# Three steps of the second latent stage inside the tail of the multi-query stage, and eight numbered banks for all stages

**Trace summary.** The page is one execution under the profiler, slowest core; times in us unless marked ns, Lnnn a source line. Parts: engine busy times, 40 slices in busy tenths (PEclk is TensorE's granted clock), DMA queues, the critical chain, the costliest instruction groups (busy, mean ns, idle before and its releaser), DMA issues.

```text
span 1141.5 us, 28746 instructions
## 1 busy us (share of the span) xinstructions
PE 1091.4 (96%) x9615; PEld 744.4 (65%) x9615; DVE 794.7 (70%) x2362; ACT 682.2 (60%) x1893; POOL 636.1 (56%) x1206
## 2 busy tenths in 40 slices
PE   8999999999999998999999999999999999999995
PEld 4566677676557755777777776556676767655774
DVE  3778888887434437888888887367888888743443
ACT  4257777776612216888888888126777777661221
POOL 6568988986625550122222222557898898662554
PEclk9989999999999999999999999999999999999998
DMA  5433553342055621000000000042343234206461
GB/s 158 104 106 96 162 155 77 91 106 69 31 218 176 216 78 45 1 2 0 0 1 0 0 2 1 20 93 48 70 106 101 75 90 106 70 30 218 145 231 63
DMA packets 54156, 95.91 MB, mean 84 GB/s; under 512 B 5966, under 2 KB 38170, under 8 KB 54032
## 3 DMA queue, kind: packets, MB, share of 16 engines
q1 hardware_dynamic: 47120, 77.27, 24.8%
q0 software_dynamic: 6912, 17.06, 4.0%
HBM read 36.23 MB, written 25.03 MB: 54 GB/s over the span
## 4 chain that ended last, share of the span: by engine, by line
PE 72%; DVE 13%; issue 6%; ACT 4%; POOL 2%; DMA 2%; SPq 0%; ACTq 0%; DVEq 0%; POOLq 0%
PE mla_mxp L875 6%; PE moe_yp L1220 6%; PE moe_hp L1211 6%; PE mla_ov L897 6%; DVE mla_mx L672 6%; PE mqa_ptp L1631 6%; PE mla_mxp L863 5%; PE mla_st L906 4%; PE mqa_ov L1646 4%; PE mla_st L851 4%; PE mqa_s L1615 3%; PE mla_misc L788 3%; PE mqa_misc L1671 3%; ACT mqa_pr L1444 2%; PE mla_mxp L906 2%
## 5 line engine op out<-in xcount | busy, mean ns | idle before, releaser
L511 ACT ACTIVATE mla_pr<-mla_st 128x512 f32<-128x512 f32 x384 | 208.2, 594 | 123.4 <-PE mla_st L851 123.1
L672 DVE TENSOR_REDUCE mla_mx<-mla_mxp 128x2 f32<-128x512 f32 (+1 forms) x384 | 246.4, 682 | 44.3 <-PE mla_mxp L875 40.4
L439 POOL TENSOR_SCALAR_AFFINE_SELECT mla_pr<-mla_pr 128x256 f32<-128x256 f32 (+1 forms) x384 | 179.5, 486 | 59.7 <-ACT mla_pr L511 54.3
L1444 ACT ACTIVATE mqa_pr<-mqa_s,mqa_nmax 128x256 f32<-128x256 f32 x256 | 118.2, 484 | 0.6
L863 PE MATMUL mla_mxp<-neg,ident_bf 128*128 128x256 bf16 (+1 forms) x384 | 100.6, 313 | 15.6 <-DVE mla_mx L672 14.4
L875 PE MATMUL mla_mxp<-stack 60*128 60x256 f32 (+1 forms) x1024 | 107.5, 309 | 0.0
L875 PEld LDWEIGHTS mla_mxp<-stack 60*128 60x128 f32 x1024 | 72.0, 187 | 44.9 <-issue 34.7
L1147 DVE TENSOR_SCALAR moe_h<-moe_hp,moe_w 128x512 f32<-128x512 f32 x44 | 32.9, 748 | 98.1 <-PE moe_hp L1211 98.1
L1451 ACT ACTIVATE mqa_pt<-mqa_ptp 128x512 f32<-128x512 f32 x128 | 78.1, 610 | 36.8 <-PE mqa_ptp L1631 35.7
L897 PE MATMUL mla_ov<-mla_pr,va 128*32 128x256 f32 (+1 forms) x2048 | 97.8, 332 | 1.8 <-POOL mla_pr L439 1.7
L851 PE MATMUL mla_st<-stack 62*128 62x256 f32 (+1 forms) x1024 | 92.4, 279 | 1.5 <-ACT mla_pr L511 1.5
(11 more groups left out here) (203 smaller groups left out, 2354.0 us busy)
## 6 DMA issues: line engine op xcount, KB each, us to landing
stack<-mla_parts SPq DMA_DIRECT2D x128, 256.0 KB, 4.5
moe_rows<-sorted_rows SPq DMA_DIRECT2D x20, 784.0 KB, 4.5
moe_w<-in_experts SPq DMA_DIRECT2D x22, 578.0 KB, 5.9
sorted_rows<-spare SPq DMA_DIRECT2D x8, 784.0 KB, 3.9
X<-middle SPq DMA_DIRECT2D x3, 512.0 KB, 6.3
moe_rows<-sorted_rows SPq DMA_DIRECT2D x2, 528.0 KB, 4.4
sorted_rows<-mla_rows,mla_pos POOLq DMA_INDIRECT x64, 2.7
middle<-moe_o,moe_ids POOLq DMA_INDIRECT x44, 2.8
```

The lines of the kernel that those rows point to most:

```text
L439: ins = pool.affine_select(out=view, in_=view, compare_op=ALU.is_ge, fill=0.0, base=0, pattern=[[0, heads], [1, P]], channel_multiplier=-1)
L511: act.activation(pr[:, 2 * v + half, :], st[half][:, :], ACT.Exp, scale=MSCALE)\
L672: dve.tensor_reduce(mx[b % 2][:, t, half * HH + h:half * HH + h + heads], heads_of(mxp[half], v), AX.X, ALU.max, negate=True).then_inc(S.m ...
L1444: ins = act.activation(pr[:, h % PR4, t, :], sp_[p % 2][m][:, t * SEQ:(t + 1) * SEQ], ACT.Exp, bias=nmax[:, h, t:t + 1], accum_out=sums[:, ...
```

**Old kernel.**

- median of 3 runs: 1145.36 us (1141.36 to 1145.46)
- the profiled execution's own time: 1143.27 us
- its span in the profile: 1141.5 us
- mean granted clock of TensorE: 0.992 of full speed
- busy: PE / DVE / ACT / POOL: 1091.4 / 794.7 / 682.2 / 636.1 us
- chain that ended last, by engine: PE 72%, DVE 13%, issue 6%, ACT 4%

**Reference program.**

```python
def ffn(x):                                  # latent attention, then experts
    x = x + mla_attention(rmsnorm(x), ...)   # 16 heads of 8, keys and values from a 64-wide latent
    return x + moe(rmsnorm(x), ...)          # 4 experts, the best one for each token
def attn(x):                                 # 8 query heads of 64, one key/value head
    xn = layer_norm(x)
    q, k, v = xn @ Wq, *split(xn @ Wkv)
    return layer_norm(softmax(q @ k.T * scale) @ v @ Wo)
x = x + 0.5 * ffn(layernorm(x))
x = x + attn(layernorm(x))
x = x + 0.5 * ffn(layernorm(x))
```

**Modification.** The programs of the latent stage are split into `start`, `slot(i, s)` and `end`, so that single slots can be issued from elsewhere. The multi-query stage's last iterations 15, 16 and 17 call `run_ahead` at the end of each of their four parts: step -4 is issued in part 3 of iteration 15, step -3 in parts 0 and 1 of iteration 16 and step -2 in its parts 2 and 3. The second latent stage itself then begins at step -1 on all engines but SyncE, whose program is issued whole as before. The filler of the second stage before step -1 is dropped (the 38 at its start, and that of `BUSY_FILL` in steps -3 and -2). All stages take their PSUM tiles from eight shared banks. The latent stage's early buffers are allocated ahead of the multi-query stage's, the rest behind them.

```diff
+AHEAD = {(NB - 1, 3): ((-4, 0, SLOTS),), (NB, 0): ((-3, 0, 3),), (NB, 1): ((-3, 3, SLOTS),), (NB, 2): ((-2, 0, 3),),
+         (NB, 3): ((-2, 3, SLOTS),)}
+REST = -1
-BUSY_START, BUSY_BETWEEN, BUSY_LOAD, BUSY_SLOT = 10, 38, 42, 2
+BUSY_START, BUSY_LOAD, BUSY_SLOT = 10, 42, 2
...
-        mxp = [pb(f"mxp{n}") for n in range(2)]
-        st = [pb(f"st{n}") for n in range(2)]
-        ov = pb("ov")
-        banks = [pb(f"misc{n}") for n in range(MISC_BANKS)]
+        banks = T.banks[0:MISC_BANKS]
+        mxp, st, ov = T.banks[3:5], T.banks[5:7], T.banks[7]
...
-            else:
-                keep_busy(st[0], BUSY_BETWEEN)
-            for i in steps:
-                for s in range(SLOTS):
...
+            def slot(i, s):
+
+                for kind, off in TURNS[s]:
...
                     if ok(i + off):
-                            if i <= 0:
+                        if i <= 0 and (L or i >= REST):
+                            keep_busy(st[0], BUSY_FILL.get(kind, 0) if i < -1 else BUSY_FIRST.get(kind, 0) if kind == "max_t" or i < 0 else 0)
...
+def run_phase(block, programs, steps):
+    @block.sync
+    def _(sp):
+        program = programs.sync(sp)
+        program.start()
+        program.run(range(FIRST_STEP, LAST_STEP))
+        program.end()
...
+    @block.tensor
+    def _(pe):
+        program = programs.tensor(pe)
+        program.start()
+        program.run(steps)
+        program.end()
...
-        xp = [pb(f"xp{n}") for n in range(2)]
-        hp = [pb(f"hp{q}") for q in range(HC)]
-        yp = [pb(f"yp{n}") for n in range(2)]
+        xp, hp, yp = T.banks[0:2], T.banks[2:6], T.banks[6:8]
...
+def run_ahead(program, i, j):
+
+    if is_int(i):
+        for step, first, end in AHEAD.get((i, j), ()):
+            for s in range(first, end):
+                program.slot(step, s)
...
-        sp_ = [[pb(f"s{n}{m}") for m in range(2)] for n in range(2)]
-        ptp = pb("ptp")
-        ovp = pb("ov")
-        qp = pb("q")
-        misc = pb("misc")
+        sp_ = [T.banks[2 * n:2 * n + 2] for n in range(2)]
+        ptp, ovp, qp, misc = T.banks[4:8]
...
                     if j >= 2 and ok(i - 1):
                         output(i - 1, j - 2, 1 - par)
+                    run_ahead(program, i, j)
+            program = following.tensor(pe)
             run(pe, iteration)
...
+            phase = mla_phase(nc, T, mla, 0, L=L, A=A)
+            for programs in phase:
+                pass
+            run_phase(block, programs, range(FIRST_STEP, LAST_STEP))
             moe_phase(nc, block, T, moe, 0, T.middle, mla.sorted)
-            mqa_phase(nc, block, T, mqa, moe.stored)
-            mla_phase(nc, block, T, mla, NB, moved=mqa.x)
+            phase = mla_phase(nc, T, mla, NB, moved=mqa.x)
+            mqa_phase(nc, block, T, mqa, moe.stored, next(phase))
+            for programs in phase:
+                pass
+            run_phase(block, programs, range(REST, LAST_STEP))
```

More of the change, by code:

```diff
@@ L250, in __init__, with nothing, run, mla_phase @@
         self.sorted = [sem(f"mla_sorted{n}") for n in range(2)]
-def mla_phase(nc, block, T, S, base, moved=None, L=None, A=None):
+def nothing():
+    pass
+class Program:
+    def __init__(self, start, slot, end):
+        self.start, self.slot, self.end = start, slot, end
+    def run(self, steps):
+        for i in steps:
+            for s in range(SLOTS):
+                self.slot(i, s)
+def mla_phase(nc, T, S, base, moved=None, L=None, A=None):
     tiles = ExitStack()
@@ L259, in sb @@
             return tiles.enter_context(nc.sbuf_tensor(f"mla{base}_{name}", shape, dt))
-        def pb(name):
-            return tiles.enter_context(nc.psum_tensor(f"mla{base}_{name}", [P, 512], F32))
         st6 = sb("st6", [P, KT, 6])
@@ L281, in mla_phase @@
         parts = [sb(f"parts{n}", [P, 4, SEQ], F32R) for n in range(2)]
[L282 to L289, removed]
-        lshift = sb("lshift", [P, KT])
[L291 to L306, removed]
+        lshift = sb("lshift", [P, KT])
         va = T.va
-        mxp = [pb(f"mxp{n}") for n in range(2)]
-        st = [pb(f"st{n}") for n in range(2)]
-        ov = pb("ov")
-        banks = [pb(f"misc{n}") for n in range(MISC_BANKS)]
+        banks = T.banks[0:MISC_BANKS]
+        mxp, st, ov = T.banks[3:5], T.banks[5:7], T.banks[7]
         misc = {kind: banks[BANK[kind]] for kind, _ in TURN_ORDER}
@@ L349, in scattered, with sync_program @@
             return ((b + base) // 2 + 1) * KT * 16
-        steps = range(FIRST_STEP, LAST_STEP)
-        @block.sync
-        def _(sp):
+        def sync_program(sp):
             def max_rows(b):
@@ L384, in spare_rows, with start @@
                     .then_inc(L.spare_rows, 16)
-            if L:
-                load_inputs(sp, T, A, L)
-            for i in steps:
+            def start():
+                if L:
+                    load_inputs(sp, T, A, L)
+            def slot(i, s):
+                if s:
+                    return
                 if ok(i):
@@ L394, in _, with gpsimd_program @@
                     stack(i + 2)
-        @block.gpsimd
-        def _(pool):
+            return Program(start, slot, nothing)
+        def gpsimd_program(pool):
             def scale_factors(b):
@@ L501, in _, with start, slot @@
-        @block.scalar
-        def _(act):
+            def start():
+                if L:
+                    make_constants(pool, T, L)
+                pool.wait_ge(T.made, 1)
+            def slot(i, s):
+                if L and i == FIRST_STEP and s == SLOTS - 1:
+                    pool.wait_ge(S.un, 1)
+                    make_buffers(pool, T, L)
+                if s == 3 and ok(i - 2):
+                    gate_factors(i - 2)
+                if s == 4 and ok(i - 2):
+                    number_rows(i - 2)
+                if s == 2 and ok(i + 3):
+                    latent_factors(i + 3)
+                    rotate(i + 3, 0)
+                if s == 3 and ok(i + 3):
+                    lower(i + 3, 0)
+                if s == 5 and ok(i + 3):
+                    rotate(i + 3, 1)
+                if s == 4 and ok(i + 4):
+                    scale_factors(i + 4)
+                off, v = SCORE_SLOTS[s]
+                if ok(i + off):
+                    causal(i + off, v)
+                if s == 0 and ok(i + 2):
+                    lower(i + 2, 1)
+                if s == 5 and ok(i - 3):
+                    scatter_rows(i - 3)
@@ L503, in copy_out, with scalar_program @@
+            return Program(start, slot, nothing)
+        def scalar_program(act):
             def copy_out(kind, b, dst, src, func=ACT.Copy, **kw):
@@ L553, in norm_sums @@
                 ins.then_inc(S.xn, 1)
[L555 to L606, removed]
@@ L608, in _, with start, slot @@
-        @block.vector
-        def _(dve):
+            def start():
+                if L:
+                    copy_marks(act, T, S, 1)
+                    act.wait_ge(L.first, 3 * 16)
+            def slot(i, s):
+                if L and i == FIRST_STEP + 1 and s == SLOTS - 1:
+                    copy_marks(act, T, S, 2)
+                if s == 2 and ok(i - 2):
+                    squares(i - 2)
+                if s == 3 and ok(i + 3):
+                    norm_latents(i + 3)
+                if s == 3 and ok(i - 2):
+                    carry_input(i - 2)
+                if s == 4 and ok(i - 2):
+                    norm_sums(i - 2)
+                if s == 5 and ok(i - 2):
+                    if L and i == 2:
+                        act.wait_ge(L.rest, 2 * 16)
+                    act.wait_ge(S.turn["gate"], n(i - 3))
+                    copy_out("gate_t", i - 2, xgT[:, :], misc["gate_t"][:, 0:SEQ], scale=T.norm2[:, 0:1])
+                if s == 0 and ok(i - 2):
+                    act.wait_ge(S.turn["wo"], n(i - 3))
+                    copy_out("out_t", i - 2, onT[:, :], misc["out_t"][:, 0:SEQ])
+                if s in VALUE_SLOTS and ok(i + VALUE_SLOTS[s][0]):
+                    take_products(i + VALUE_SLOTS[s][0], VALUE_SLOTS[s][1])
+                if s == 0 and ok(i):
+                    act.wait_ge(S.turn["max_t"], n(i))
+                    act.wait_ge(S.maxrow, (n(i) - 1) * MAXROW_DMAS)
+                    act.activation(mt_hi[:, :], misc["max_t"][0:MH, 0:SEQ], ACT.Copy).then_inc(S.mt_hi, 1)
+                if s == 0 and ok(i + 2):
+                    upper(i + 2, 1)
+                if s == 1 and ok(i + 3):
+                    act.wait_ge(S.turn["q"], n(i + 2))
+                    copy_out("un_t", i + 3, unT[:, :], misc["un_t"][:, 0:SEQ], scale=T.norm1[:, 0:1])
+                if s == 3 and ok(i + 3):
+                    upper(i + 3, 0)
+                if s == 4 and ok(i + 3):
+                    act.wait_ge(S.turn["v"], n(i + 1))
+                    act.wait_ge(S.turn["k"], n(i + 1))
+                    copy_out("latent_t", i + 3, latT[:, (i + 3) % 2, :], misc["latent_t"][0:LAT, 0:SEQ], ACT.Identity,
```

(199 more changed lines are left out.)

**Estimate beforehand.** The join was taken to be bound by one batch's dependent chain through ScalarE, VectorE and GpSimd, with TensorE the path only in name. 1145.4 - 13.3 + 1.5 gave about 1133.5 us, range 1127 to 1140 us.

**Effect.** The edit hardly moved the run time (-0.47%).

The changed kernel takes 1141.28 us (median of 20 runs, 1135.45 to 1147.04) against 1145.38 us before (20 runs, 1141.36 to 1149.47). The ratio is 0.9953, 95% interval 0.9938 to 0.9969. It is faster by 4.1 us, and 11.9 us were forecast. The profiled execution took 1139.48 us, its span is 1137.8 us.

What follows compares the result with a forecast made beforehand.

Steps and rivals of the forecast that it cites:

- the earlier start: Join of multi-query and second latent stage: un_t can start near 715.4 instead of 728.7, 13.3 us earlier.
- nothing later gives the gain back: After the join: the second stage's batches follow at their own rate, so the gain stays.
- Those two cancel: In the join: 2 to 4 us lost by the chain without filler against 3 us charged for the norm.
- 13.3 - 1.5: Whole forecast gain: 13.3 us from starting un_t sooner, less 1.5 us for the clock.
- The estimate of 2 to 4 us: Chain from un_t to the first scores, 19.0 us before, could lose 2 to 4 us without filler.
- The charge of 3 us: Last batch's output norm, now on VectorE and GpSimd ahead of the first maxima, costs 3 us.
- 1 to 2 us were charged: New fill of the join: the clock likelier than not falls and stretches matmuls, costing 1 to 2 us.
- the doubled matmuls: Matmuls stretched by a clock fall in the join: mostly hidden behind other engines, 1 to 2 us charged.
- last value products: Multi-query tail on TensorE: with the output projection about 3 us of work, falling into the chain's waits and costing nothing.

Runs made afterwards that it cites:

- its five variants: Changed kernel plus 40 fillers; norm in step 2; both; norm spread over steps 3 to 10; spread norm with fillers: 1138.13, 1140.57, 1136.00, 1135.07, 1133.47 us.

**Why the prediction was wrong.**

**Main cause.** Of the 13.2 us that the earlier start won, 5.9 us were lost because the output norm of the multi-query stage's last batches stands on VectorE and GpSimd ahead of the first maxima (the row maxima of the first scores) of the second latent stage: with the norm moved out of there, 5.5 to 5.7 us of them came back. Another 3.0 us were lost from un_t to the first scores, 2.7 of them because TensorE's clock fell to 0.50 (1.2 GHz). 4.3 us were left, and the median fell by 4.1 us, from 1145.38 to 1141.28.

**The earlier start held.** The forecast was that un_t, the turning of batch 0 with which the chain of the second latent stage begins on TensorE, could follow row statistics, factors and normalisation at once, 13.3 us sooner. It starts 2.62 us after the last transposes of the multi-query stage instead of 15.79, 13.2 us sooner. That nothing later gives the gain back held too: from the first shifted scores (those computed with the maxima, written to `st`, at 767.99 us before and 764.35 after) to the end both profiles show 373.5 us.

**"Those two cancel" failed.** The forecast let the chain from un_t to the first scores shrink by 2 to 4 us without its filler (matmuls whose result nobody reads) and charged 3 us for the norm. Both sizes were wrong: at full clock the chain grew by 0.3 us, and the norm cost 5.9. With 2.7 us for the clock the gain was 13.2 - 0.3 - 5.9 - 2.7 = 4.3 us, where 13.3 - 1.5 had been summed up.

The chain had next to nothing to lose. In the kernel before, ScalarE and TensorE show it around latent_t, the turning of the latent:

```profile
733.06 0.77 ACT L530 ACTIVATE mla_latn<-mla_lat,mla_lshift,mla_lrs 128x64 f32<-128x64 f32 x2 [3.41 <-POOL mla_lshift L420]
```

```profile
731.11 2.97 PE L906 MATMUL mla_st<-neg,ident_bf 128*128 128x512 bf16 x13
733.97 0.38 PE L784 MATMUL mla_misc<-ident,mla_latn 128*64 128x128 f32 x2
```

The input of latent_t is ready at 733.83 and latent_t starts at 733.97: the 13 fillers filled a wait, they made none. With 40 filler matmuls, cut to the new waits, the changed kernel's chain took 19.26 us, against 18.99 us before. The estimate of 2 to 4 us rested on no row.

The norm cost 5.9 us, not 3. With it moved behind the first shifted scores, into step 2 of the latent stage, the stretch from first scores to first shifted scores fell from 26.22 to 20.74 us, and with it spread over steps 3 to 10 to 20.54 (20.31 before). With it spread and nothing else changed, the kernel took 1135.07 us, on another chip, and its ratio to the kernel before beside it was 0.9900 instead of 0.9953, 6.1 us of 1145.4.

The charge of 3 us was near the wait itself (scores ready at 738.9, first maxima at 742.5). It left out TensorE, which idles 2.41 us behind that wait and then worked at half clock until 748. Against the kernel with the norm spread, 3.2 us are the longer way from the first scores to TensorE's next un_t (4.59 us against 1.40), and 2.5 us are matmuls at half clock behind it. With the norm spread the clock was at 0.88 between 735 and 740 and at 1.00 from there. That the norm kept the clock down in the changed kernel is not shown, as it was at 0.50 ahead of the wait too, from 735 to 740, with TensorE busy all 5 us. With the 40 filler matmuls the order is plain: the clock was at 1.00 up to the wait, which took 4.58 us there, and fell to 0.50 in it, and moving the norm then took the stretch from 27.20 to 20.54 us.

Nor had the norm been free beside the filler. In the kernel before, the last addition of its output to X stands on GpSimd directly ahead of the second latent stage's first factors, which start at 723.76:

```profile
723.07 0.73 POOL L1424 TENSOR_TENSOR X<-X,mqa_o_b 128x256 f32<-128x256 f32 x1
```

The earlier start took the chain past the norm, and it met it again ahead of the first maxima.

The Trainium skill's "TensorE: Matmul & The Clock Gate" (Architectural detail: the array is 16× 32×32, not 1× 128×128) calls VectorE a strict first-in, first-out engine. The trace agrees: VectorE idled 1.95 us at the norm, up to 740.29, though the scores behind it were ready from 738.9.

**The clock was rightly expected to fall and priced too low.** 1 to 2 us were charged; the chain from un_t to the first scores took 21.95 us at the low clock and 19.26 with the clock held by 40 filler matmuls, 2.7 us. The forecast took the doubled matmuls for hidden, but un_t, latent, latent_t and k each stand in the chain. The q projection of batch 1 took 2.02 us instead of 1.08 with the clock held. The multi-query stage's last value products, which were to cost nothing, took 1.97 us instead of 1.08. ScalarE, which copies their result first, came to latent_t's input at 721.72, though the factors for it were ready at 720.56. So latent_t followed un_t by 6.44 us, against 5.34 with the clock held and 5.28 before. The ground for expecting the fall was weak: it was read from a window of the first latent stage with TensorE busy 4.02 of 5 us, and in the changed kernel the same window, with the same 4.02 us, shows no fall.

**The two losses hide each other.** Filler alone left the ratio at 0.9948 (0.9953 without): the scores came sooner and then waited 4.58 us for VectorE behind the norm. Only with the norm out of the way does the join, from the last transposes to the first shifted scores, show nearly the whole gain: 42.4 us with filler and late norm, 50.8 in the changed kernel, 55.1 before. With filler and the norm spread the kernel took 1133.47 us, beside 1147.09 us for the kernel before on the same chip, ratio 0.9884 (0.9856 to 0.9911). What filler adds to the spread norm (0.9900 to 0.9884) is inside the intervals; that it holds the clock is shown by the traces alone.

**Ruled out and open.** That dropping 102 filler matmuls brought the gain: with that alone the kernel before took 1149.03 us, ratio 1.0040. Open is why the profiles of the kernels with a late norm, and of the kernel before without its filler, show the clock falling again further on, between 755 and 990 us, and take 4 to 11 us longer from the first shifted scores to the end. There is one profile of each, and the times of the changed kernel alone spread from 1135.45 to 1147.04 us, so it is not shown that these falls belong to the kernels. Moving the norm from step 2 to steps 3 to 10 brought the ratio from 0.9967 to 0.9900, but the falls did not vanish from the profiled executions. The eight shared banks were not tried alone; the rest, 373.5 us on both sides, shows no cost of theirs.

**What to carry to other kernels.**

When the head of one stage is pulled into the tail of another, list for every engine what of the tail still stands in its program ahead of the first thing that the new stage waits for: the pulled steps go past part of it and meet it again further on. Push such work behind the join in small pieces, and keep as much filler as fills the waits. Before counting filler as time to be won, look whether the operand behind it was ready when it ended.

**What the runs showed of the hardware.**

Taking 102 filler matmuls out made the kernel before slower: 1149.03 us against 1144.62 us. In its profile the clock stood at 0.50 from 725 to 750 us, where it was at 1.00 with the filler.

The clock does not fall at the same place in every run. In the first latent stage, whose program was the same in the changed kernel and its five variants, it was down between 50 and 65 us in some profiles, between 275 and 285 us in others, and in one not at all. The last transposes of the multi-query stage then started at 713.06 to 713.38 us, at 711.75 and 713.56 us, and at 709.20 us: the start came 2.6 to 4.4 us later with such a fall. In the 20 runs of the changed kernel a mean clock of 0.988 went with 1135.45 us and 0.975 with 1147.04 us.
